# Cross attention with 16-wide heads: the score matmuls read 16 and 17 partitions instead of 32

## The chip, the cores and the metric

The kernel runs on one core of a Trainium2 chip. Its time is the device time of one execution in microseconds (us); three executions gave 3005.41 us as the median, 3002.06 the lowest and 3006.02 the highest. TensorE multiplies (PE in the rows, PEld for its weight loads), VectorE is DVE, ScalarE is ACT, GpSimd is POOL, SyncE is SP.

## The reference

Two decoder layers on `x` of shape (4, 512, 256). The first has a Mamba and attention block, a cross attention with 16 heads of 64, and a switch of 8 experts; the second a block attention with rotary embedding, a cross attention with 16 heads of 16, and 16 experts with chosen tokens. The change is in the second cross attention alone:

```python
H = N_HEADS                      # 16
E = D // H                       # 256 // 16 = 16
q = (Q @ Wq + bq).reshape(B, L, H, E)
k = (K @ Wk + bk).reshape(B, S, H, E)
v = (V @ Wv + bv).reshape(B, S, H, E)
scale = 1.0 / np.sqrt(E)
scores = jnp.einsum('blhe,bshe->bhls', q, k)
A = jax.nn.softmax(scale * scores, axis=-1)
out = jnp.einsum('bhls,bshd->blhd', A, v).reshape(B, L, H * E)
return out @ We + be
```

Here 4 batch elements, 512 queries and 512 keys. The sum that gives a score runs over 16 numbers.

## The kernel before, in words

Everything is float32 in one SBUF arena, and the order on each engine is written out by hand with semaphores. The phases of the second layer run batch element by batch element: block attention, cross attention, router input.

For the cross attention the queries and keys lie transposed in `q4` and `k4`, each 128 partitions by 4 groups by 512 positions. A group holds four heads, one at each of the start partitions 0, 32, 64 and 96 (`32 * j`). A head has 16 numbers (`LE`), so it fills 16 of its 32 partitions. The weights and the bias are laid out with zeros behind each head (`heads` in `_lay_out`), so partitions 16 to 31 of a head are zero, with one exception: `vecs[LE::32, V_BK:V_BK + 4] = 1.0` makes partition 16 of every key head 1. Partition 16 of the query head is zero at first; later the negative maximum of each query's scores is added there, so that the second product gives score minus maximum.

TensorE computes the scores twice.

- `scores_for_max(u)` (L1224), u from 0 to 63: for one head and 128 queries the scores against all 512 keys, 128 x 512 in PSUM. VectorE takes the negative maximum of each row of it (`row_max`, L2253 for the first 16, L2256 for the others). The first 16 tiles use banks 4 to 7, the others rotate over banks 1 to 3 and wait until VectorE has drained the bank (`LBM.fill`).
- `rows_of_max(g)` (L1235) transposes the maxima of a group, and VectorE adds them to `q4` (`add_rows`, L2260).
- `scores_less_max(v)` (L1246), v from 0 to 31: for two heads and 128 keys the scores of all 512 queries, two banks. ScalarE takes the exponential of both at once, 128 x 1024 (L1755).
- `weigh_heads(v)` (L1256), at every second v: the sum over keys of weights times values, four 128-row, 32-column matmuls side by side.

The loop over v issues `scores_less_max(v + 1)`, then two tiles of `scores_for_max` while there are any left (24 are ahead of the loop, so they last for 20 of the 32 steps), now and then a transpose (L1235, L1265, L1273), and at odd v `weigh_heads`. Of the texts below, a "pair of steps" is two turns of this loop, from one `weigh_heads` to the next.

Two neighbouring calls name other start partitions, so their matmuls fall into other strips of the array. `block_scores` of the block attention (L1137) already reads 16 partitions at each start, with 64 columns of weights.

Of the kernel before, what the change touches and what calls it, by code (L numbers as in the profile page):

```python
# [7 lines left out]
P = 128  # L8
# [11 lines left out]
LH, LE, BLK = 16, 16, 64  # L20
# [117 lines left out]
def decoder_program(nc, A, out):  # L138
# [5 lines left out]
    with ctx:  # L144
# [17 lines left out]
        def take(*shape, at=None):  # L162
            n = int(np.prod(shape))
            o = top[0] if at is None else at
            if at is None:
                top[0] += n
                assert top[0] <= WORDS, top[0]
            v = arena[:, o:o + n]
            if len(shape) == 2:
                v = v.rearrange("p (a b) -> p a b", a=shape[0])  # L170
            if len(shape) == 3:
                v = v.rearrange("p (a b c) -> p a b c", a=shape[0], b=shape[1])
            return v
# [142 lines left out]
        q4, k4 = take(4, L, at=scores_at), take(4, L, at=scores_at + 4 * L)  # L316
# [30 lines left out]
        bank = [psum[:, i, :] for i in range(8)]  # L347
# [288 lines left out]
        def _(pe):  # L636
            mm, transpose = nc.tensor.matmul, nc.tensor.transpose

            def acc(dst, pairs):

                for i, (w, x) in enumerate(pairs):
                    r = mm(dst, w, x, start=i == 0, stop=i == len(pairs) - 1)  # L642
                return r
# [47 lines left out]
            for s in range(B + 2):  # L691
# [18 lines left out]
                if 0 <= b3:  # L710
                    wa(a_delta, 1, b3)
                    mm(bank[6], ones1[32:33, :], a_bc[32:33, :], start=True, stop=True).then_inc(a_turned.sem, 1)
                    for q in range(NC):
                        r = transpose(bank[7][:, 32 * q:32 * q + 32], a_bc[0:32, q * P:(q + 1) * P], ident[0:32, 0:32])
# [3 lines left out]
                if b1 < B:  # L718
                    wa(a_roots, KD, b1)
                    for c in range(NC):  # L720
                        r = acc(bank[5][:, c:c + 1], [(sq[:, k, c * P:(c + 1) * P], mean1[:, 0:1]) for k in range(KD)])
# [4 lines left out]
                if b1 < B:  # L726
                    for half, f, n in ((0, a_r0, 1), (1, a_r1, 5)):
# [3 lines left out]
                        for c in range(NC):  # L731
                            r = mm(bank[4 + half][:, c * P:(c + 1) * P], f[:, c:c + 1].broadcast_to([P, P]), ident,
                                   start=True, stop=True)
# [9 lines left out]
            for b in range(B):  # L743
                def w(s, n):
                    pe.wait_ge(s.sem, s.at(n, b))
# [66 lines left out]
                for i, k in enumerate(Y_ORDER):  # L812
                    w(yz_ready, max(i + 1, 2))
                    for m in range(KD):
                        r = mm(tiles[m], w_out[:, k, m * P:(m + 1) * P], dl[:, k, :], start=i == 0, stop=i == KI - 1)
# [16 lines left out]
                t = LA.fill(pe, b, "v", 0)  # L832
                for c in range(NC):
                    r = acc(t[:, c * P:(c + 1) * P], [(xn[:, k, c * P:(c + 1) * P], w_v[:, k, :]) for k in range(KD)])
# [66 lines left out]
                for m in range(2):  # L901
                    t = LV.fill(pe, b, "down", m)
# [59 lines left out]
                for k in range(8):  # L962
# [3 lines left out]
                    for m in range(KD):  # L966
                        r = mm(tiles[m], w_xo[:, k, m * P:(m + 1) * P], xqT[:, k, :], start=k == 0, stop=k == 7)
# [10 lines left out]
                for half in range(2):  # L978
                    t = LA.fill(pe, b, "xn", half)
                    for c in (2 * half, 2 * half + 1):  # L980
                        for k in range(KD):
                            o = (c % 2) * D + k * P
                            r = transpose(t[:, o:o + P], xn[:, k, c * P:(c + 1) * P], ident)
                    r.then_inc(LA.full.sem, 1)
                t = LV.fill(pe, b, "logit", 0)
                for c in range(NC):
                    r = acc(t[:, c * E0:(c + 1) * E0], [(xn[:, k, c * P:(c + 1) * P], w_r0[:, k, :]) for k in range(KD)])
# [17 lines left out]
            for n in range(NT0):  # L1005
                i, j = n // 2, n % 2
                pe.wait_ge(ld_t[j].sem, ld_t[j].at(ld_t[j].per, i))
                pe.wait_ge(g_sb.sem, g_sb.at(j, i))
                for m in range(KH):
                    r = acc(bank[4 * j + 1 + m // 4][:, (m % 4) * P:(m % 4 + 1) * P],  # L1010
                            [(w1b[j][:, k, m * P:(m + 1) * P], xg0T[j][:, k, :]) for k in range(KD)])
# [7 lines left out]
                for m in range(KH):  # L1019
                    if m % 4 == 0:  # L1020
                        pe.wait_ge(hm_sb.sem, hm_sb.at(2 * j + 1 + m // 4, i))
                    r = mm(y, h0T[j][:, m, :], w2b[j][:, m, :], start=False, stop=m == KH - 1)
# [82 lines left out]
            for b in range(B):  # L1105
# [6 lines left out]
                for i in range(2):  # L1112
                    t = LBA.fill(pe, 0, f"v2_{b}", i)
                    for c in range(2):
                        o = (2 * i + c) * P
                        r = acc(t[:, c * D:(c + 1) * D], [(xn[:, k, o:o + P], w_v1[:, k, :]) for k in range(KD)])
                    r.then_inc(LBA.full.sem, 1)
                pe.wait_ge(ld_cB.sem, ld_cB.at(16, b))
                for i in range(2):
                    t = LBV.fill(pe, 0, f"yv{b}", i)  # L1120
                    for c in range(2):
                        r = acc(t[:, c * D:(c + 1) * D],
                                [(ctxB[:, k, (2 * i + c) * P:(2 * i + c + 1) * P], w_yv[:, k, :]) for k in range(KD)])
# [91 lines left out]
                def scores_for_max(u):  # L1215

                    g, qc, j = u // LH, u // 4 % NC, u % 4
                    if u < LH:
                        if u >= 4:
                            w(s1_max, u - 3)  # L1220
                        t = bank[4 + j]
                    else:
                        t = LBM.fill(pe, b, ("max", u))
                    mm(t, q4[32 * j:32 * j + 32, g, qc * P:(qc + 1) * P], k4[32 * j:32 * j + 32, g, :],  # L1224
                       start=True, stop=True).then_inc((s1_full if u < LH else LBM.full).sem, 1)

                def rows_of_max(g):
# [10 lines left out]
                def scores_less_max(v):  # L1238

                    g, kc, j0 = v // 8, v // 2 % NC, 2 * (v % 2)  # L1240
                    if v % 8 == 0:
                        w(LBM.drained, LBM.upto(("row", g)))
                    if v >= 2:
                        w(p1_ready, v - 1)
                    for j in (j0, j0 + 1):
                        r = mm(bank[4 + 2 * (v % 2) + j % 2], k4[32 * j:32 * j + 32, g, kc * P:(kc + 1) * P],  # L1246
                               q4[32 * j:32 * j + 32, g, :], start=True, stop=True)
                    r.then_inc(s2_full.sem, 1)

                def weigh_heads(v):  # L1250
# [25 lines left out]
                for qc in range(NC):  # L1276
                    if qc == 0:
                        act_has(f"yq{b}", 1)
                    if qc >= 2:
                        project(LBA, f"yq{b}", qc, w_yq, xn)  # L1280
                    for u in range(NC * qc, NC * (qc + 1)):
                        scores_for_max(u)
                act_has(f"yq{b}", 4)
                scores_for_max(16)
                scores_for_max(17)
                rows_of_max(0)
                for u in range(18, MAX_AHEAD):
                    scores_for_max(u)
                scores_less_max(0)
                for v in range(V1):  # L1290
                    g, i = v // 8, v % 8
                    if v + 1 < V1:
                        scores_less_max(v + 1)
                    for u in range(MAX_AHEAD + 2 * v, min(MAX_AHEAD + 2 * v + 2, U1)):
                        scores_for_max(u)
                    if i == 3 and g > 0:
                        flip(g - 1)
                    if i == 5 and g < 3:
                        rows_of_max(g + 1)
                    if i == 6 and g == 2:  # L1300
                        flip_back(0)
                    if v % 2 == 1:
                        weigh_heads(v)
# [4 lines left out]
                for k in range(KD):  # L1308
# [5 lines left out]
                    for m in range(KD):  # L1314
                        r = mm(tiles[m], w_ye[:, k, m * P:(m + 1) * P], oTb[:, k, :], start=k == 0, stop=k == KD - 1)
# [19 lines left out]
                for half in range(2):  # L1335
                    t = LBA.fill(pe, 0, f"xn{b}", half)
                    for c in (2 * half, 2 * half + 1):
                        for k in range(KD):
                            o = (c % 2) * D + k * P
                            r = transpose(t[:, o:o + P], xnf[b][:, k, c * P:(c + 1) * P], ident)  # L1340
                    r.then_inc(LBA.full.sem, 1)
                t = LBV.fill(pe, 0, f"logit{b}", 0)
                for c in range(NC):
                    r = acc(t[:, c * E1:(c + 1) * E1], [(xnf[b][:, k, c * P:(c + 1) * P], w_r1[:, k, :]) for k in range(KD)])
# [8 lines left out]
            for i in range(15):  # L1353
                for c in range(CH):
                    if c % (CH // 2) == 0:
                        pe.wait_ge(cnt_ready.sem, cnt_ready.at(2 * c // CH + 1, i))
                    r = mm(bank[0][:, 0:3 * E1], ones16, ge[:, c, :], start=c == 0, stop=c == CH - 1)
# [40 lines left out]
            for n in range(E1):  # L1398
                j, more = n % 2, n + 1 < E1
                pe.wait_ge(ld_e[j].sem, ld_e[j].at(48, n // 2))  # L1400
                pe.wait_ge(xe_sb.sem, xe_sb.at(1, n))
                for m in range(KH):
                    if m >= 3:
                        pe.wait_ge(he_ready.sem, he_ready.at(m - 2, n))
                    t = bank[3 + m % 3]
# [7 lines left out]
                for hf in range(2):  # L1413
                    for k in range(KH):
                        if hf == 0 and k >= KH - 3:
                            pe.wait_ge(he_ready.sem, he_ready.at(k + 1, n))
                        r = mm(bank[6 + hf][:, 0:D], h1[:, k, hf * P:(hf + 1) * P], wdb[j][:, k, :],  # L1417
                               start=k == 0, stop=k == KH - 1)
# [1222 lines left out]
```

## Time and profile before

| | |
|---|---|
| median of three runs | 3005.41 us |
| the profiled execution's own time | 3005.41 us |
| its span, first to last instruction | 3003.6 us |
| granted TensorE clock, mean over the span | 0.928 |
| TensorE (PE) busy | 2674.7 us, 89% |
| VectorE busy | 1450.4 us, 48% |
| ScalarE busy | 1085.8 us, 36% |
| GpSimd busy | 682.3 us, 23% |

Busy time is the time in which at least one instruction of an engine runs, so matmuls that run side by side count once. The granted clock is a share of 2.4 GHz: 1.00 is 2.4 GHz and 0.50 is 1.2 GHz; values between them are means over a stretch that has both. Each float32 matmul and each of its weight loads leaves two records. A tile such as 32*128 is rows (partitions read) by columns of weights.

The kernel's phases can be told by the lines that run in them; the second cross attention's matmuls run from 1837.0 to 2513.3 us, in four stretches of 94 to 104 us with block attention and other work between them.

### The profile page before, as it was taken

How to read it: one execution, taken by the hardware profiler on the slowest of the kernel's cores; microseconds unless marked ns; L12 is line 12 of the kernel's file. 1: busy time of each engine (PE TensorE's matmuls, PEld its weight loads, DVE VectorE, ACT ScalarE, POOL GpSimd, SP SyncE). 2: the span in 40 equal slices, each digit the busy share in tenths (PEclk: the TensorE clock that was granted, in tenths of full speed). 3: DMA queues.
4: the chain of work that ended last, by engine and by line, in shares of the span. 5: the costliest groups of instructions: out<-in, count | busy, mean ns of one | idle time of the engine just before them, and what ended most of it. 6: DMA issues, size and time to landing. Idle time of an engine off the chain costs nothing. (4 is left out here: it accounts for less than half of the span.)

```text
span 3003.6 us, 40190 instructions
## 1 busy us (share of the span) xinstructions
PE 2674.7 (89%) x16417; PEld 1586.3 (53%) x16417; DVE 1450.4 (48%) x2233; ACT 1085.8 (36%) x1885; POOL 682.3 (23%) x364
## 2 busy tenths in 40 slices
PE   7679999999999999999959969989989898699997
PEld 4255534754275425653248844453552543487776
DVE  5565346832875366733711135445444553644432
ACT  4673245622563255523412223343434433011111
POOL 0255034900663055702520020000000000022222
PEclk8889999999999999999969977998989998799999
DMA  5540002100030003100059810010100102044442
GB/s 193 215 163 22 0 1 109 44 1 0 7 138 8 1 1 118 35 0 1 8 209 348 324 45 8 8 29 8 22 22 1 22 8 87 17 150 149 168 163 67
DMA packets 62127, 219.26 MB, mean 73 GB/s; under 512 B 12293, under 2 KB 28122, under 8 KB 45178
## 3 DMA queue, kind: packets, MB, share of 16 engines
q1 hardware_dynamic: 45802, 187.39, 17.3%
q0 software_dynamic: 9568, 18.75, 2.5%
q10 hardware_dynamic: 6576, 10.57, 1.0%
q8 instruction: 130, 2.13, 0.3%
q14 instruction: 51, 0.42, 0.0%
HBM read 172.50 MB, written 39.99 MB: 71 GB/s over the span
## 5 line engine op out<-in xcount | busy, mean ns | idle before, releaser
L642 PE MATMUL psum<-arena 128*128 128x256 f32 (+7 forms) x4224 | 1109.0, 414 | 65.4 <-ACT arena L1500 11.5
L642 PEld LDWEIGHTS psum<-arena 128*128 128x128 f32 (+1 forms) x4224 | 690.4, 199 | 433.9 <-issue 320.3
L2460 POOL TENSOR_TENSOR arena<-arena 128x1024 f32<-128x1024 f32 x128 | 300.1, 2386 | 111.7 <-DVE arena L1963 96.4
L1963 DVE TENSOR_TENSOR_SCAN arena<-arena,psum 128x512 f32<-128x512 f32 x256 | 291.5, 1201 | 26.3 <-PE psum L783 18.1
L783 PEld LDWEIGHTS psum<-arena 128*128 128x128 f32 x2048 | 243.0, 198 | 47.6 <-ACT arena L1530 40.3
L783 PE MATMUL psum<-arena 128*128 128x128 f32 x2048 | 253.7, 283 | 1.9 <-issue 1.9
L2495 POOL DMA_INDIRECT arena<-xn,arena x32 | 31.6, 989 | 921.8 <-DVE arena L2402 870.6
L2467 POOL TENSOR_TENSOR arena<-arena 128x1024 f32<-128x1024 f32 x32 | 76.0, 2376 | 654.6 <-ACT arena L1618 654.6
L2057 DVE SCALAR_TENSOR_TENSOR arena<-psum,arena 128x1024 f32<-128x1024 f32 x128 | 156.9, 1244 | 80.4 <-PE psum L928 80.1
L1618 ACT ACTIVATE arena<-arena 128x1024 f32<-128x1024 f32 x128 | 146.7, 1146 | 110.1 <-DVE arena L2057 109.9
L1224 PE MATMUL psum<-arena 32*128 32x512 f32 x512 | 179.4, 699 | 3.1 <-DVE arena L2253 3.1
L1755 ACT ACTIVATE arena<-psum 128x1024 f32<-128x1024 f32 x128 | 125.0, 1022 | 113.8 <-PE psum L1246 113.8
L1795 ACT ACTIVATE arena<-psum 128x256 f32<-128x256 f32 x128 | 49.2, 384 | 319.8 <-PE psum L642 315.3
L1523 ACT ACTIVATE arena<-arena 128x512 f32<-128x512 f32 x256 | 162.9, 708 | 0.0
L2256 DVE TENSOR_REDUCE arena<-psum 128x1 f32<-128x512 f32 x192 | 123.5, 686 | 71.8 <-PE psum L1224 71.1
L2471 POOL TENSOR_TENSOR arena<-arena 128x1024 f32<-128x1024 f32 x64 | 151.4, 2365 | 10.1 <-ACT arena L1618 1.2
L939 PE MATMUL psum<-arena 128*64 128x512 f32 x512 | 138.2, 617 | 15.5 <-ACT arena L1618 7.4
L928 PE MATMUL psum<-arena 64*128 64x512 f32 x512 | 142.5, 638 | 2.7 <-ACT arena L1596 2.7
L2041 DVE RECIPROCAL arena<-arena 128x256 f32<-128x256 f32 x64 | 110.9, 1743 | 46.1 <-ACT arena L1610 46.1
L1246 PE MATMUL psum<-arena 32*128 32x512 f32 x512 | 127.6, 669 | 3.7 <-ACT arena L1755 3.7
L1417 PE MATMUL psum<-arena 128*128 128x256 f32 x512 | 117.0, 380 | 0.0
L1530 ACT ACTIVATE arena<-arena 128x128 f32<-128x128 f32 x256 | 81.5, 390 | 82.7 <-PE psum L783 60.4
(289 smaller groups left out, 2985.3 us busy)
## 6 DMA issues: line engine op xcount, KB each, us to landing
arena<-in_W SPq DMA_DIRECT2D x46, 1024.0 KB
arena<-c_rows SPq DMA_DIRECT2D x32, 512.0 KB, 3.7
arena<-in_Wg SPq DMA_DIRECT2D x16, 1024.0 KB
arena<-in_Wu SPq DMA_DIRECT2D x16, 1024.0 KB
arena<-in_Wd SPq DMA_DIRECT2D x16, 1024.0 KB
arena<-in_xT SPq DMA_DIRECT2D x8, 512.0 KB, 5.4
zs_all<-arena SPq DMA_DIRECT2D x4, 1024.0 KB, 3.9
ut_all<-arena SPq DMA_DIRECT2D x4, 1024.0 KB, 8.8
```

Source lines behind the costliest of these rows:

```text
L642: r = mm(dst, w, x, start=i == 0, stop=i == len(pairs) - 1)
L783: r = mm(bank[4 + c][:, q * P:(q + 1) * P], duT[:, q, c * P:(c + 1) * P], diag[n % 2][:, q, :], start=True, stop=True)
L928: i = mm(bank[2 + 2 * (u % SBUFS) + r], xkT[64 * r:64 * r + 64, hp, kc * P:(kc + 1) * P], xqT[64 * r:64 * r + 64, hp, :], start=True, stop ...
L939: i = mm(bank[0][64 * r:64 * r + 64, :], v1[:, kc, 2 * hp + r, :], t2[u % TBUFS][:, r, :], start=kc == 0, stop=kc == NC - 1)
L1224: mm(t, q4[32 * j:32 * j + 32, g, qc * P:(qc + 1) * P], k4[32 * j:32 * j + 32, g, :], start=True, stop=True).then_inc((s1_full if u < LH e ...
L1246: r = mm(bank[4 + 2 * (v % 2) + j % 2], k4[32 * j:32 * j + 32, g, kc * P:(kc + 1) * P], q4[32 * j:32 * j + 32, g, :], start=True, stop=True)
L1523: A_(dA[n % 2][:, c, :], dl[:, c, :], ACT.Exp, scale=aneg[:, c, n:n + 1]).then_inc(dA_ready.sem, 1)
L1618: A_(t2[u % TBUFS], rl[u % RBUFS], ACT.Square, scale=0.125, bias=vec[:, V_NB:V_NB + 1])\
L1963: V.tensor_tensor_scan(hs[n % 3][:, c, :], dA[n % 2][:, c, :], bank[4 + c], 0.0, ALU.mult, ALU.add)\
L2057: V.scalar_tensor_tensor(rl[u % RBUFS], t, minus_nb8, bound[:, kc, :].unsqueeze(1).broadcast_to([P, 2, L]), ALU.max, ALU.min).then_inc(rel ...
L2460: nc.gpsimd.tensor_tensor(h, h, c_all[:, n % CBUFS, :].unsqueeze(1).broadcast_to([P, 2, L]), ALU.mult)\
L2471: nc.gpsimd.tensor_tensor(t, t, t2[kc], ALU.add).then_inc(tsum_step.sem, 1)
```

## The change

Both score products read fewer partitions of each head. The first reads the head's 16 numbers, `32 * j` to `32 * j + LE`. The second reads 17, the 16 numbers and the partition with the 1 of the keys and the negative maximum of the queries. The products that are no longer summed are zeros: partitions 17 to 31 hold zeros, and in the first product partition 16 of the queries is still zero. Start partitions, columns, banks, waits, order and all other instructions stay.

```diff
-                    mm(t, q4[32 * j:32 * j + 32, g, qc * P:(qc + 1) * P], k4[32 * j:32 * j + 32, g, :],
+                    mm(t, q4[32 * j:32 * j + LE, g, qc * P:(qc + 1) * P], k4[32 * j:32 * j + LE, g, :],
                        start=True, stop=True).then_inc((s1_full if u < LH else LBM.full).sem, 1)
...
-                        r = mm(bank[4 + 2 * (v % 2) + j % 2], k4[32 * j:32 * j + 32, g, kc * P:(kc + 1) * P],
-                               q4[32 * j:32 * j + 32, g, :], start=True, stop=True)
+                        r = mm(bank[4 + 2 * (v % 2) + j % 2], k4[32 * j:32 * j + LE + 1, g, kc * P:(kc + 1) * P],
+                               q4[32 * j:32 * j + LE + 1, g, :], start=True, stop=True)
```

## Rows read from the trace of the kernel before

**Rows 1.** The page, head and part 1: busy us (share) and instructions.

```profile
span 3003.6 us, 40190 instructions
...
PE 2674.7 (89%) x16417; PEld 1586.3 (53%) x16417; DVE 1450.4 (48%) x2233; ACT 1085.8 (36%) x1885; POOL 682.3 (23%) x364
```

**Rows 2.** Windows: length, busy PE, PEld, DVE, ACT, POOL (instructions), granted clock, DMA.

```profile
1830.00:1924.00 94.00, 85.74 (x452) 30.77 (x451) 47.01 (x76) 38.80 (x43) 0.00 (x0) 0.93 0.02 6
...
2420.00:2518.00 98.00, 88.44 (x467) 31.44 (x466) 48.30 (x80) 40.39 (x45) 0.00 (x0) 0.95 0.00 1
sum 400.00, PE 364.77 PEld 134.55 DVE 194.54 ACT 164.05 POOL 0.00; mean PE 91.19 PEld 33.64 DVE 48.63 ACT 41.01 POOL 0.00
```

**Rows 3.** Windows inside the first stretch, the same columns.

```profile
1846.00:1850.00 4.00, 2.61 (x14) 0.85 (x12) 3.49 (x7) 0.69 (x1) 0.00 (x0) 1.00 0.00 0
1850.00:1863.00 13.00, 11.98 (x40) 6.21 (x44) 7.60 (x13) 3.66 (x4) 0.00 (x0) 0.51 0.00 1
1863.00:1902.00 39.00, 38.12 (x229) 11.67 (x221) 25.87 (x42) 19.23 (x21) 0.00 (x0) 0.99 0.00 0
1902.00:1924.00 22.00, 17.79 (x121) 5.58 (x122) 2.75 (x6) 11.79 (x13) 0.00 (x0) 1.00 0.00 1
```

**Rows 4.** Waits, 1862 to 1902: who waited for whom, us, times, longest.

```profile
ACT arena L1755 <- PE psum L1246: 18.1, 10, 2.7
DVE arena L2256 <- PE psum L1224: 14.8, 10, 2.1
```

**Rows 5.** Timeline, PE, second stretch: start us, us, instructions, [idle before <-releaser].

```profile
2052.90 1.22 PE L1246 MATMUL psum<-arena 32*128 32x512 f32 x1
...
2057.93 1.22 PE L1246 MATMUL psum<-arena 32*128 32x512 f32 x2 [0.70 <-ACT arena L1755]
...
2059.95 1.94 PE L1256 MATMUL psum<-arena 128*32 128x512 f32 x8
2061.82 0.73 PE L1246 MATMUL psum<-arena 32*128 32x512 f32 x2
...
2063.82 1.12 PE L1224 MATMUL psum<-arena 32*128 32x512 f32 x2
2064.87 1.07 PE L1256 MATMUL psum<-arena 128*32 128x512 f32 x8
2065.87 0.70 PE L1246 MATMUL psum<-arena 32*128 32x512 f32 x2
```

**Rows 6.** Timeline, PE, end of the first stretch.

```profile
1912.75 1.07 PE L1256 MATMUL psum<-arena 128*32 128x512 f32 x8 [0.93 <-ACT arena L1755]
...
1916.00 1.07 PE L1256 MATMUL psum<-arena 128*32 128x512 f32 x8 [0.52 <-ACT arena L1755]
```

**Rows 7.** Single lines: records, duration ns min/median/max, first and last start, form.

```profile
L1224 PEld LDWEIGHTS psum<-arena x512: 181/184/333, 1837.0 to 2490.5; 32*128 32x128 f32 x171
L1224 PE MATMUL psum<-arena x512: 585/589/1217, 1837.0 to 2490.9; 32*128 32x512 f32 x171
...
L712 PE MATMUL psum<-arena x8: 588/640/692, 56.8 to 153.8; 1*128 1x512 f32 x8
...
L967 PE MATMUL psum<-arena x128: 590/592/697, 485.3 to 1493.1; 128*128 128x512 f32 x128
...
L1137 PEld LDWEIGHTS psum<-arena x1024: 127/131/227, 1782.3 to 2386.0; 16*64 16x64 f32 x171
...
L1165 PEld LDWEIGHTS psum<-arena x1024: 129/135/228, 1790.8 to 2404.4; 64*64 64x64 f32 x171
```

**Rows 8.** Groups by form: busy us, mean ns | idle before, releasers.

```profile
L642 PE MATMUL psum<-arena 128*128 128x512 f32 x1280 | 611.8, 626 | 38.6 <-ACT arena L1500 11.5 <-DMA arena<-in_xT 7.2 <-DVE arena L1815 5.3
...
L642 PE MATMUL psum<-arena 128*33 128x512 f32 x32 | 16.2, 651 | 10.8 <-ACT arena L1506 10.8
```

**Rows 9.** Timeline, PE: eight records of L1224, 64 of L1137.

```profile
1836.96 1.14 PE L1224 MATMUL psum<-arena 32*128 32x512 f32 x8
...
1782.32 0.91 PE L1137 MATMUL psum<-arena 16*64 16x64 f32 x64 [1.42 <-DMA arena<-arena]
```

## The prediction

> **What bounds the kernel now.** I read the page's first part first: TensorE is busy for 2674.7 of 3003.6 us, 89% [rows 1]. So a change on TensorE could reach the end, if it makes its work shorter or longer. Then I asked for the four stretches in which the second cross attention runs, one for each batch element [rows 2]: 400 us in all, TensorE busy 364.77 us of them, VectorE 194.54, ScalarE 164.05. These are the only stretches the change touches; the reader should see that they are 13% of the span, and that TensorE leads in all four.
>
> Inside one of them the loop over steps has two halves. From 1863 to 1902 us TensorE is busy 38.12 of 39 us, with its clock at 0.99 [rows 3]; here both pieces run, the scores for the maximum (L1224) and the scores of the softmax (L1246). The list of waits of about that stretch (1862 to 1902) says who waits for whom: ScalarE's exponentials wait 18.1 us for L1246 and VectorE's maxima 14.8 us for L1224, the two longest entries of the list [rows 4]. TensorE ends the waits. From 1902 to 1924 us the maxima are done, TensorE is busy only 17.79 of 22 us, and a pair of steps takes 3.25 us (1912.75 to 1916.00), with up to 0.93 us idle for ScalarE's exponential [rows 6]. In the first half a pair of steps takes 4.05 us (2061.82 to 2065.87 at the full clock): 3.05 us for 16 records of the two changed lines, 1.00 us for eight of L1256 [rows 5].
>
> How to count: each float32 matmul of the program leaves two records, so 256 matmuls of each changed line are 512 records each.
>
> **The change part by part.** It removes no instruction, adds none and moves none. Semaphores and waits stay where they are. 256 matmuls of L1224 read 16 partitions of both operands where they read 32, and 256 of L1246 read 17. Sizes along the free axis stay: 128 columns of weights, 512 moving columns. The start partitions stay at 0, 32, 64 and 96. The question is therefore whether one such instruction gets cheaper with fewer rows, and whether four of them still run side by side.
>
> Term 1, a matmul's own time. The trace has 512-column float32 matmuls of three heights. Their shortest records are 588 ns with 1 row, 585 ns with 32 and 590 ns with 128 [rows 7]. From 128 rows to 1 there is nothing to gain: 5 ns, and the sign is not even steady. I take 0 for 32 to 16 or 17 rows. The bound on the other side comes from a size that is no multiple of 32: the 33-column matmul of L642 has a mean of 651 ns against 626 for the 128-column one [rows 8]. These means mix both clock levels, so 25 ns is an upper bound. If it held for the 17 rows of L1246, a pair of steps has eight such records, four of them one behind the other at most since they come in pairs side by side, 4 x 25 = 0.1 us, or 0.2 us if none shares; 16 pairs in four batch elements make 64 x 0.2 = 13 us at the most.
>
> Term 2, the weight loads. L1224's load has a median of 184 ns with 32 rows. With 64 columns, where the trace has two heights, 16 rows take 131 ns (L1137) and 64 rows 135 (L1165) [rows 7]. So 48 rows fewer are worth 4 ns, and 16 rows fewer perhaps 1.3 ns. The loads lie under running matmuls, in the steady loop nearly all of them: busy 11.67 us of weight load beside 38.12 us of matmul [rows 3]. Exposed are those behind a wait, one for ScalarE's and one for VectorE's hand-over in each of 32 steps and four batch elements: 256 x 1.3 ns = 0.3 us. If all 1024 loads counted with 4 ns each, it would be 4 us. I take 0. The Trainium skill (TensorE: Matmul & The Clock Gate, section LDWEIGHTS) says that a load goes by its columns and not by its rows at all; by that rule term 2 is exactly zero, while the trace shows those 4 ns. By the page nothing is left of rival C below; by the trace a few ns are.
>
> Term 3, side by side. Eight records of L1224 at four start partitions take 1.14 us together where one alone takes 0.59 [rows 9]: the four row strips work at once. That short tiles keep this is shown by L1137: 64 records with 16 rows, also starting at 0, 32, 64 and 96, take 0.91 us together [rows 9], 14 ns each, where one weight load alone takes 131 ns. I take 0 for this term.
>
> Other engines: VectorE still takes maxima over 128x512 in PSUM, ScalarE still takes exponentials over 128x1024; neither sees the height of the product. The DMAs are not touched.
>
> Sum: the profiled execution took 3005.41 us, which is also the median of the three runs (3002.06 to 3006.02); its span is 3003.6 and 1.8 us lie around it. 3005.41 + 0 + 0 + 0 = 3005 us. The bounds of the terms are -4 and +13 us.
>
> **The rivals.** A, slower: the clock. Even now the clock is not always up: in the first of the four stretches the granted clock is 0.51 from 1850 to 1863 us, after 4 us in which TensorE was busy 2.61 us at full clock, with L1224 [rows 3]. In the loop behind it the clock stayed up. No row here has 16-row tiles over a long stretch; if they do not hold the clock as the 32-row tiles do, it is down in the whole loop. The price from the rows at either level: at half clock eight records take 2.02 us (2057.93 to 2059.95) and L1256 takes 1.87 us (to 2061.82) [rows 5]; a pair of steps is 2 x 2.02 + 1.87 = 5.91 us against 4.05. With the slower first pair (2052.90 to 2057.93 is 5.03 us, plus 1.87) it is 6.90. That is 1.86 to 2.85 us more in each of ten pairs. In the last six, 2.02 + 1.87 us plus nothing to 0.93 us of wait stand against 3.25 [rows 6]: 0.64 to 1.57 more. Per batch element 22.4 to 37.9 us, four of them 90 to 152, the middle 121 us: 3126 us. For it speaks the dip itself. Against it: the clock also held at 1.00 from 1902 to 1924 us [rows 3], where half of the attention's records are short tiles and TensorE idles a fifth of the time; and L1137 shows that a 16-row tile works in its strip as a 32-row one does, so nothing but the height written in the instruction changes. It decides from the point at which the clock stays at half over more than the first dozen us of a stretch. I give it 13%.
>
> B, slower: two heights. In the loop 16-row and 17-row tiles now alternate. If these were different arrangements of the array, L1224 and L1246 would no longer run beside each other. Then in each pair of steps the 16 records go two at a time, in eight rounds; a round of 512 columns costs 0.50 us (L1256 does its eight records, four at a time, in two rounds of 1.00 us together [rows 5]). That is 4.0 us against 3.05, 0.95 more in 40 pairs: 38 us, 3043 us. A related rule stands in the Trainium skill (TensorEngine Tiling (Array Packing), Key Properties): a change of the tiling mode, not of the tile alone, drains the engine. By it, were 16 and 17 rows two modes, B would come; were both the 32-row mode, nothing would. In this trace L1256 (128*32) starts 1.05 us after the last two L1224 records whose own time is 1.12 us [rows 5], so even between two visibly different shapes no gap is seen. 2%.
>
> C, faster: a shorter tile frees something, a few ns in every hand-over. Term 2 bounds it at 4 us, 3001 us, which is not beyond 0.2%. A real gain would need a lower latency than rows 7 show for a single row. 6% for anything more than that, up to 10 us.
>
> **How the numbers follow.** A measurement of this kernel tells about 0.2%, 6 us, from no change. Forecast (no change): 79%. A 13%, B 2%, C 6%. Of the forecast's share I put 1 point each to faster and slower, for a drift between runs. That gives faster 7%, same 77%, slower 16%. The time is 3005 us. The range takes the terms' bounds, -4 and +13, and the spread of the three runs, about 4 us, at its lower end together with part of C: 2996 to 3018 us. Left out are A and B, 15%, and the far end of C. The likeliest case alone would be 3000 to 3010.
>
> **What would show it.** In the new profile L1224 and L1246 appear as 16*128 and 17*128 tiles, 512 records each, with shortest durations of 585 ns within 3 ns, and loads near 184 ns: terms 1 and 2. The pair of steps stays at 4.05 us at full clock, with both lines' records running over each other: term 3 and B. The four stretches keep their 400 us in all, and the granted clock in the loop stays above 0.9: A. Wrong I am if the loop shows 0.5 over most of its length, if the two lines follow each other without overlap, or if a record of either line is shorter by tens of ns.

## The result, and the profile after

The changed kernel is slower: 3112.74 us, the median of four runs (3097.73 to 3140.54), against 3003.86 us, the median of four runs of the kernel before (3002.06 to 3006.02). The ratio is 1.0372, with a 95% interval from 1.0299 to 1.0447. The forecast was no change, 3005 us, with a range of 2996 to 3018. What came is rival A, which had been given 13% and a price of 3126 us.

The first look goes to the page of the changed kernel: its head, part 1 (busy us, share, instructions) and the clock line of part 2, one digit for each fortieth of the span.

```profile
span 3121.5 us, 40190 instructions
...
PE 2789.4 (89%) x16417; PEld 1618.8 (52%) x16417; DVE 1454.4 (47%) x2233; ACT 1090.8 (35%) x1885; POOL 682.2 (22%) x364
...
PEclk9889999999999999999699765886987977799999
```

The clock line of the kernel before:

```profile
PEclk8889999999999999999969977998989998799999
```

The numbers of instructions are those of [rows 1], and VectorE, ScalarE and GpSimd work as long as before, within 5 us. TensorE is busy 114.7 us longer (2789.4 against 2674.7) with the same 16417 matmuls, and its clock line has a five, three sixes and five sevens in its second half, where the kernel before has one six and three sevens. A busy engine that needs longer for the same number of instructions has got slower ones; the lines by form say which. The columns are busy us, mean ns of one record, idle time before. First the kernel before, then the changed kernel.

```profile
L783 PE MATMUL psum<-arena 128*128 128x128 f32 x2048 | 253.7, 283 | 1.9 <-issue 1.9
L1224 PE MATMUL psum<-arena 32*128 32x512 f32 x512 | 179.4, 699 | 3.1 <-DVE arena L2253 3.1
...
L1246 PE MATMUL psum<-arena 32*128 32x512 f32 x512 | 127.6, 669 | 3.7 <-ACT arena L1755 3.7
...
L1256 PE MATMUL psum<-arena 128*32 128x512 f32 x512 | 72.4, 639 | 16.8 <-ACT arena L1755 16.8
```

```profile
L783 PE MATMUL psum<-arena 128*128 128x128 f32 x2048 | 253.4, 283 | 1.9 <-issue 1.9
L1224 PE MATMUL psum<-arena 16*128 16x512 f32 x512 | 241.5, 953 | 3.1 <-DVE arena L2253 3.1
L1246 PE MATMUL psum<-arena 17*128 17x512 f32 x512 | 189.9, 944 | 2.8 <-ACT arena L1755 2.8
...
L1256 PE MATMUL psum<-arena 128*32 128x512 f32 x512 | 104.9, 905 | 16.1 <-ACT arena L1755 16.0
```

L1256, which the change does not touch, has gone from a mean of 639 ns to 905, nearly as much as the two changed lines; L783, which runs in another phase, has 283 as before. So it is not the 16-row instruction that is slow but the stretch in which it runs. The four passes of the cross attention, cut from the first L1224 to the last L1256, show the granted clock in the column ahead of the two last (DMA share and GB/s). First the kernel before, cut the same way, then the changed kernel.

```profile
1837.00:1923.00 86.00, 77.74 (x425) 26.91 (x424) 45.79 (x75) 36.37 (x39) 0.00 (x0) 0.92 0.00 1
...
sum 347.20, PE 313.26 PEld 107.27 DVE 183.06 ACT 145.48 POOL 0.00; mean PE 78.32 PEld 26.82 DVE 45.77 ACT 36.37 POOL 0.00
```

```profile
1842.90:1970.30 127.40, 119.87 (x425) 38.33 (x424) 47.04 (x75) 37.38 (x39) 0.00 (x0) 0.54 0.00 0
2079.90:2189.70 109.80, 101.53 (x421) 34.26 (x424) 46.65 (x75) 37.16 (x39) 0.00 (x0) 0.67 0.00 1
2298.40:2408.20 109.80, 101.52 (x421) 34.19 (x424) 46.65 (x75) 37.16 (x39) 0.00 (x0) 0.67 0.00 1
2516.90:2626.70 109.80, 101.53 (x425) 34.18 (x424) 46.66 (x75) 37.16 (x39) 0.00 (x0) 0.67 0.00 1
sum 456.80, PE 424.45 PEld 140.95 DVE 187.00 ACT 148.86 POOL 0.00; mean PE 106.11 PEld 35.24 DVE 46.75 ACT 37.21 POOL 0.00
```

The passes grew from 347.2 to 456.8 us, by 109.6. The profiled execution took 3123.31 us, 117.9 more than before; the other 8.3 us of its span lie outside the passes (2664.7 against 2656.4). Nothing ties them to the change: the same rest was 2654.4 to 2665.7 us in the experiments below, in no order of heights, and 2665.7 in the fastest of them. Within a pass the clock was granted at one of two levels, so the time at half clock is 2 x (1 - granted clock) x length. Summed over the four passes it is 59 us before and 335 us after.

The timeline of TensorE in the changed kernel shows one pair of steps at each level (start, us, instructions).

```profile
1885.64 1.94 PE L1256 MATMUL psum<-arena 128*32 128x512 f32 x8
1887.50 1.22 PE L1246 MATMUL psum<-arena 17*128 17x512 f32 x2
1887.52 1.22 PE L1224 MATMUL psum<-arena 16*128 16x512 f32 x2
...
1892.42 1.94 PE L1256 MATMUL psum<-arena 128*32 128x512 f32 x8
...
2155.88 1.07 PE L1256 MATMUL psum<-arena 128*32 128x512 f32 x8
2156.88 0.70 PE L1246 MATMUL psum<-arena 17*128 17x512 f32 x2
2156.89 0.70 PE L1224 MATMUL psum<-arena 16*128 16x512 f32 x2
...
2159.89 1.66 PE L1256 MATMUL psum<-arena 128*32 128x512 f32 x8
```

At half clock a pair takes 6.78 us (1885.64 to 1892.42), at full clock 4.01 us (2155.88 to 2159.89), against 4.05 before [rows 5]. At either level L1246 and L1224 start 10 to 20 ns apart and run over each other. The single lines of the changed kernel (records: duration min/median/max) close the point:

```profile
L1224 PEld LDWEIGHTS psum<-arena x512: 181/283/333, 1842.9 to 2601.5; 16*128 16x128 f32 x171
L1224 PE MATMUL psum<-arena x512: 585/1056/1218, 1842.9 to 2602.4; 16*128 16x512 f32 x171
...
L1246 PE MATMUL psum<-arena x512: 585/1056/1218, 1864.0 to 2624.5; 17*128 17x512 f32 x171
```

The shortest records are 585 ns, as with 32 rows [rows 7]; the median has moved to the half-clock duration.

### The profile page after: what moved, and what is told of

The parts are those of the page before. It is cut to its first block and busy times, and to the rows that moved or that the text cites. A ratio compares the mean times of both kernels' runs of the same rounds, so it can differ in the third digit from the quotient of the medians.

```text
span 3121.5 us, 40190 instructions
## 1 busy us (share of the span) xinstructions
PE 2789.4 (89%) x16417; PEld 1618.8 (52%) x16417; DVE 1454.4 (47%) x2233; ACT 1090.8 (35%) x1885; POOL 682.2 (22%) x364
## 5 line engine op out<-in xcount | busy, mean ns | idle before, releaser
L642 PE MATMUL psum<-arena 128*128 128x256 f32 (+7 forms) x4224 | 1112.6, 415 | 68.1 <-ACT arena L1500 11.5
L642 PEld LDWEIGHTS psum<-arena 128*128 128x128 f32 (+1 forms) x4224 | 688.6, 199 | 440.6 <-issue 323.7
L783 PEld LDWEIGHTS psum<-arena 128*128 128x128 f32 x2048 | 242.9, 198 | 47.5 <-ACT arena L1530 40.3
L783 PE MATMUL psum<-arena 128*128 128x128 f32 x2048 | 253.4, 283 | 1.9 <-issue 1.9
L1224 PE MATMUL psum<-arena 16*128 16x512 f32 x512 | 241.5, 953 | 3.1 <-DVE arena L2253 3.1
L1246 PE MATMUL psum<-arena 17*128 17x512 f32 x512 | 189.9, 944 | 2.8 <-ACT arena L1755 2.8
L1224 PEld LDWEIGHTS psum<-arena 16*128 16x128 f32 x512 | 86.2, 275 | 90.0 <-issue 42.7
```

The lines of the kernel that those rows point to most:

```text
L783: r = mm(bank[4 + c][:, q * P:(q + 1) * P], duT[:, q, c * P:(c + 1) * P], diag[n % 2][:, q, :], start=True, stop=True)
L1224: mm(t, q4[32 * j:32 * j + LE, g, qc * P:(qc + 1) * P], k4[32 * j:32 * j + LE, g, :], start=True, stop=True).then_inc((s1_full if u < LH e ...
L1246: r = mm(bank[4 + 2 * (v % 2) + j % 2], k4[32 * j:32 * j + LE + 1, g, kc * P:(kc + 1) * P], q4[32 * j:32 * j + LE + 1, g, :], start=True, ...
```

## The experiments

The theory after the result: nothing is slower in the 16- and 17-row matmuls themselves; what they no longer do is hold TensorE's clock. Its rivals: each short height has a cost of its own; two different heights in one loop disturb each other; the odd 17 rows do. Ratios are to the kernel before on the same chip, with the 95% interval. Times in passes come from windows cut as above.

**One line at a time.** `max16` changes L1224 alone:

```diff
-                    mm(t, q4[32 * j:32 * j + 32, g, qc * P:(qc + 1) * P], k4[32 * j:32 * j + 32, g, :],
+                    mm(t, q4[32 * j:32 * j + LE, g, qc * P:(qc + 1) * P], k4[32 * j:32 * j + LE, g, :],
```

> Only the scores for the maximum (L1224) read 16 partitions; the softmax scores (L1246) read 32 as before. Theory, the clock: the height written in the instruction decides whether the loop holds full clock. With half of the short tiles at 32 the loop still starts at half clock after the head (as before), stays there for some pairs of steps (6.8 us against 4.05) until the transposes of a group come, and then holds full clock: 3015 to 3045 us. Rival 1, a 16-row matmul is slow by itself or each height costs for its own part: half of the 109 us, about 3058. Rival 2, two different heights in one loop: here 16 and 32 alternate, so as slow as the changed kernel, about 3113.

Measured: 3018.57 us, ratio 1.0048 (1.0030 to 1.0065).

`sc17` changes L1246 alone:

```diff
-                        r = mm(bank[4 + 2 * (v % 2) + j % 2], k4[32 * j:32 * j + 32, g, kc * P:(kc + 1) * P],
-                               q4[32 * j:32 * j + 32, g, :], start=True, stop=True)
+                        r = mm(bank[4 + 2 * (v % 2) + j % 2], k4[32 * j:32 * j + LE + 1, g, kc * P:(kc + 1) * P],
+                               q4[32 * j:32 * j + LE + 1, g, :], start=True, stop=True)
```

> Only the softmax scores (L1246) read 17 partitions; L1224 reads 32 as before. Theory, the clock: first half of the loop as in max16, and the second half, where only L1246 and L1256 are left, loses its cushion too: 3015 to 3065 us. Rival 1, cost per instruction: the other half of the 109 us, about 3058; rival 2, two heights alternating: about 3113; rival 3, the odd 17 rows alone are the cause: about 3113 here and 3005 in max16.

Measured: 3015.11 us, ratio 1.0045 (1.0026 to 1.0065).

Half the change costs about 0.5%, both halves 3.7%. That the parts don't add up rules out a cost per instruction, which would have put each near 3058; and 32 beside 16 and 32 beside 17 are two heights in one loop without harm. A fall of the clock can behave so: with one of the two lines at 32 rows a pass keeps 0.87 to 0.91. Where the 0.5% lies is read from a pass cut in three: the head until the first L1246, the first half of the loop until the last L1224, and the second half. First the second pass of the kernel before, then the second pass of `max16`, which its third and fourth repeat (89.2 us each):

```profile
2033.00:2052.90 19.90, 17.43 (x59) 7.22 (x59) 13.51 (x22) 2.06 (x3) 0.00 (x0) 0.80 0.00 1
2052.90:2098.20 45.30, 44.59 (x253) 15.00 (x250) 28.12 (x46) 22.25 (x24) 0.00 (x0) 0.90 0.00 1
2098.20:2120.60 22.40, 17.32 (x114) 5.11 (x116) 4.06 (x9) 12.05 (x13) 0.00 (x0) 1.00 0.00 1
```

```profile
2036.60:2056.20 19.60, 17.13 (x58) 7.37 (x58) 13.52 (x22) 2.06 (x3) 0.00 (x0) 0.81 0.00 1
2056.20:2101.80 45.60, 44.89 (x254) 15.20 (x250) 28.16 (x46) 22.28 (x24) 0.00 (x0) 0.90 0.00 1
2101.80:2125.80 24.00, 18.91 (x116) 5.63 (x116) 4.04 (x9) 12.03 (x13) 0.00 (x0) 0.93 0.00 1
```

Head and first half of the loop are nearly the same, against what was expected (some pairs more at half clock); 1.6 us are lost in the second half, where the clock dips. In the kernel before the head is at 0.80 in the second and third pass and at 0.86 and 0.95 in the first and fourth, and the second half is below 1.00 in the third pass alone (0.92). In `max16` the head is at 0.74 to 0.81 and the second half at 0.93 in all four. So dips that came in some passes before now come in every one; a pass takes 89.6 us on average, against 86.8.

**One height for both lines.** `both24`, `both20` and `both17` write `32 * j + 24`, `+ 20` and `+ 17` in all four places:

```diff
-                    mm(t, q4[32 * j:32 * j + 32, g, qc * P:(qc + 1) * P], k4[32 * j:32 * j + 32, g, :],
+                    mm(t, q4[32 * j:32 * j + 24, g, qc * P:(qc + 1) * P], k4[32 * j:32 * j + 24, g, :],
...
-                        r = mm(bank[4 + 2 * (v % 2) + j % 2], k4[32 * j:32 * j + 32, g, kc * P:(kc + 1) * P],
-                               q4[32 * j:32 * j + 32, g, :], start=True, stop=True)
+                        r = mm(bank[4 + 2 * (v % 2) + j % 2], k4[32 * j:32 * j + 24, g, kc * P:(kc + 1) * P],
+                               q4[32 * j:32 * j + 24, g, :], start=True, stop=True)
```

> Both lines read 24 partitions, so one height only and no odd one. Theory, the clock: between 32 and 16 rows, the loop holds full clock once it has it, but comes back to it later than before: 3015 to 3050 us, with the low clock at the start of each loop. Rival 2 (two heights) and rival 3 (odd 17): no change, 3004. A rule that counts 32-row strips: no change, 3004.

Measured: 3014.65 us, ratio 1.0043 (1.0028 to 1.0058).

> Both lines read 20 partitions. With 24 the two lines cost 10 us, with 16 and 17 together 105 to 109. Theory: a fall like a step and not like a slope, since a loop at half clock also fills the array less per time; 20 rows lie on one side or the other, or the four passes differ: either 3014 to 3030 (holds full clock once it has it) or 3060 to 3115. A cost in proportion to the rows left out would give 3050 to 3085 from a line through 32, 24 and 17 rows only if its slope changed at 24; a straight line through 32 and 17 (109 us) would have given 58 at 24 and is out already.

Measured: 3075.38 us (3053.31 to 3095.93), ratio 1.0225 (1.0159 to 1.0291).

> Both lines read 17 partitions: one height, but odd. Theory, the clock follows the heights written in the instructions: as the changed kernel within 15 us, 3095 to 3120. Rival 2, that the mixture of 16 and 17 is the cause: back near 3004 to 3015.

Measured: 3098.47 us, ratio 1.0321 (1.0288 to 1.0355).

`both17` has one height and costs about what 16 and 17 cost together, so neither the mixture nor an oddity of 17 beside 16 is the cause. `both24` and `both20` have neither a mixture nor an odd height, and fill the same number of 32-row strips as before; that both are slower rules out a count of strips as well. From 32 over 24 to 20 and 17 rows the loss is 0, 10, 68 and 91 us over the runs of before on the same chip: it starts late and then rises fast. The time of `both20` alone would also fit a cost in proportion (3050 to 3085 us), which the expectation names beside its own 3060 to 3115. The four passes of `both20`, the same columns as above, show why one run differs from the next:

```profile
1841.20:1949.10 107.90, 99.64 (x422) 33.69 (x424) 46.72 (x75) 37.02 (x39) 0.00 (x0) 0.69 0.00 0
2061.50:2167.40 105.90, 97.64 (x423) 32.98 (x424) 46.53 (x75) 37.01 (x39) 0.00 (x0) 0.71 0.00 1
2276.20:2369.50 93.30, 85.06 (x425) 29.12 (x424) 46.02 (x75) 36.59 (x39) 0.00 (x0) 0.84 0.00 1
2478.00:2581.20 103.20, 94.94 (x425) 32.02 (x424) 46.35 (x75) 36.91 (x39) 0.00 (x0) 0.74 0.00 1
```

The same instructions in the same order take 93.3 us in one pass and 107.9 in another, with the clock at 0.84 and 0.69. ScalarE is busy 37 us in each. When the full clock is won back differs from pass to pass, and the time of the pass follows.

**Extra work that holds the clock.** If the clock is the cause, more matmuls could make the kernel faster. `stir` is a bf16 matmul of constants (`ident16`, and `three16`, a view of three constant tiles) into a bank that the next real matmul overwrites (`start=True`), so nothing of the result changes.

```diff
+        three16 = arena[:, C_COLS + V_COLS + P:C_COLS + V_COLS + P + 3 * P // 2].bitcast(bf16)
...
+                def stir(dst, n, lo=0, hi=P):
+
+                    mm(dst[:, 0:n], ident16[lo:hi, :], three16[lo:hi, 0:n], start=True, stop=True)
...
+                    if 4 <= u < MAX_AHEAD:
+                        for i in range(2 if u < LH else 1):
+                            stir(t, 384, 32 * j, 32 * j + 32)
...
-                    if g == 0:
-                        w(s1_max, LH)
-                    else:
+                    if g > 0:
                         w(LBM.drained, LBM.upto(("max", LH * g + LH - 1)))
                     t = LBM.fill(pe, b, ("row", g))
+                    if g == 0:
+                        for i in range(4):
+                            stir(t, 384)
+                        w(s1_max, LH)
```

That is the work of the head: it stands ahead of the maxima's tiles u = 4 to 23, and in the place where TensorE waits for VectorE's first 16 maxima. `before_head` adds it to the kernel before.

> The kernel before (32 rows) with extra matmuls in the head of each pass only: bf16 ones in the same strip ahead of the tiles u = 4 to 23, and four full-height ones while TensorE waits for the maxima; each writes what the next real matmul overwrites. Theory, the clock: the half-clock piece of about 13 us at head and start of the loop goes, a pair at its start takes 4.05 us instead of 5.9 to 6.9: 2975 to 2998 us. Without the clock: the same or up to 10 us longer, 3004 to 3014.

Measured: 2994.51 us against 3007.90, ratio 0.9951 (0.9932 to 0.9970). Its passes:

```profile
1844.30:1928.30 84.00, 76.14 (x461) 27.04 (x460) 45.72 (x75) 36.36 (x39) 0.00 (x0) 0.98 0.00 1
2037.10:2119.50 82.40, 74.55 (x458) 26.63 (x460) 45.71 (x75) 36.36 (x39) 0.00 (x0) 1.00 0.00 1
2228.30:2310.70 82.40, 74.56 (x461) 26.62 (x460) 45.70 (x75) 36.36 (x39) 0.00 (x0) 1.00 0.00 1
2419.50:2501.90 82.40, 74.56 (x461) 26.59 (x460) 45.72 (x75) 36.36 (x39) 0.00 (x0) 1.00 0.00 1
```

The clock is at 1.00 in three passes and 0.98 in the first. 36 matmuls more in each pass (461 records against 425), and TensorE's busy time is shorter, 299.8 us in the four passes against 313.3. The passes take 331.2 us instead of 347.2. This is the kernel that beats both.

`before_row` keeps only the four full-height ones ahead of the first transposes.

> The kernel before (32 rows) with only the four full-height extra matmuls ahead of the first transposes of maxima, none ahead of the head's tiles. Asks which part of the extra head work earns the 10 to 13 us. Theory: the clock falls in the second half of the head, where the wait for the maxima is; if these four alone hold it, 2990 to 2998; if the tiles before it already let it fall, 3000 to 3007.

Measured: 3000.06 us, ratio 0.9979 (0.9967 to 0.9991); passes 338.4 us, 34 us of them at half clock. That is the lower edge of the expectation's second case. A little over half of the gain comes from these 16 matmuls of the whole program (347.2 to 338.4 of 347.2 to 331.2).

`after_head` adds the head's work to the changed kernel.

> The changed kernel (16 and 17 rows) with the extra matmuls of the head only. Theory, the clock: if low clock is only inherited from the head (a state that the loop keeps because slower matmuls fill the array less per time), the loop starts at full clock and keeps it: 2980 to 3010 us. Otherwise 16 and 17 rows cannot hold the clock even from full clock, it falls within the first few pairs and stays: 3080 to 3115 us. I expect the second, with 3 to 1.

Measured: 3107.75 us (3096.80 to 3117.53), ratio 1.0344 (1.0314 to 1.0373). The extra work does not hold the whole head at full clock here (19.5 us at 0.90 in the second pass), but its last 10 us are, and then the clock falls at the start of the loop. Two windows of the second pass, the end of the head and what follows:

```profile
2055.00:2064.50 9.50, 8.72 (x59) 4.44 (x59) 7.02 (x12) 1.37 (x2) 0.00 (x0) 0.98 0.00 0
2065.00:2088.00 23.00, 22.74 (x86) 8.65 (x89) 11.39 (x18) 8.34 (x8) 0.00 (x0) 0.51 0.00 1
```

So the low clock is not merely handed down from the head: with 16 and 17 rows it falls in the loop, from full clock too.

`both24_head` adds it to `both24`.

> 24 rows in both lines, with the extra matmuls of the head as in the kernel before with head work (2994.5). Theory: 24 rows cost only the low clock that they inherit at the start; with the head held at full clock they cost nothing: within 5 us of 2994. If 24 rows have a cost of their own in the loop: 3000 to 3010.

Measured: 3016.24 us, ratio 1.0023 (1.0010 to 1.0037). The expectation of 2994 missed. Its passes take 354.5 us with 64 us at half clock, so with 24 rows the same extra work no longer holds the clock. Its first and second head show how far the expectation was tested:

```profile
1838.60:1859.50 20.90, 19.35 (x93) 9.12 (x93) 13.76 (x22) 2.06 (x3) 0.00 (x0) 0.83 0.00 1
2037.90:2055.70 17.80, 16.25 (x93) 8.01 (x93) 13.51 (x22) 2.06 (x3) 0.00 (x0) 1.00 0.00 1
```

Only the second head was at full clock; in the other three it was 0.83 to 0.87. I had taken 24 rows to be free once the head is held. In the one pass that meets the condition they are not: it took 86.0 us at 0.95, against 82.4 at 1.00 with 32 rows.

`after_stir` adds to `after_head` two full-height extra matmuls in each step of the loop:

```diff
+                    for j in (j0, j0 + 1):
+                        stir(bank[4 + 2 * (v % 2) + j % 2], 384)
                     for j in (j0, j0 + 1):
                         r = mm(bank[4 + 2 * (v % 2) + j % 2], k4[32 * j:32 * j + LE + 1, g, kc * P:(kc + 1) * P],
```

> The changed kernel (16 and 17 rows) with extra matmuls that only keep the array busy: full-height bf16 matmuls of 384 columns, two ahead of each step's scores and four where the engine waits for the maxima, and short ones ahead of the head's tiles. They write into the bank that the next real matmul overwrites, so nothing else changes. Theory, the clock: full clock through the four passes, a pair of steps at 4.05 us plus 4 x 0.16 us of extra work: 2995 to 3035 us in spite of more work. Any rival without the clock (short tiles slow by themselves, heights, strips): more work makes it longer than 3113 us, about 3140.

Measured: 3109.61 us, ratio 1.0356 (1.0338 to 1.0374). Neither number of the expectation: it is not faster, and not longer than the changed kernel either. The second pass, cut into head, first half of the loop and second half, for the changed kernel and then for `after_stir`, shows two opposite answers:

```profile
2079.90:2099.60 19.70, 17.23 (x58) 7.42 (x58) 13.52 (x22) 2.06 (x3) 0.00 (x0) 0.81 0.00 1
2099.60:2165.40 65.80, 65.09 (x253) 21.29 (x250) 29.03 (x46) 22.71 (x24) 0.00 (x0) 0.55 0.00 0
2165.40:2189.70 24.30, 19.21 (x114) 5.55 (x116) 4.10 (x8) 12.38 (x13) 0.00 (x0) 0.90 0.00 1
```

```profile
2055.40:2077.80 22.40, 20.85 (x100) 9.42 (x100) 15.47 (x25) 2.06 (x3) 0.00 (x0) 0.84 0.00 1
2077.80:2127.80 50.00, 50.00 (x289) 14.89 (x288) 26.30 (x43) 22.95 (x23) 0.00 (x0) 0.90 0.00 1
2127.80:2172.70 44.90, 42.71 (x143) 10.87 (x138) 4.03 (x8) 12.88 (x13) 0.00 (x0) 0.58 0.00 0
```

In the first half of the loop 16 and 17 rows with extra work hold 0.90 and take 50.0 us instead of 65.8, though TensorE has 36 records more to run. A pair there takes 4.44 us (from one `weigh_heads` to the next, 2100.45 and 2104.89 us). In the second half, where L1224 has ended, the clock falls all the same and 24.3 us become 44.9; the fourth pass took the same 117.3 us. The first pass, cut the same way, did not stay down:

```profile
1842.10:1865.90 23.80, 22.25 (x100) 10.01 (x99) 15.77 (x25) 2.06 (x3) 0.00 (x0) 0.78 0.00 1
1865.90:1916.10 50.20, 50.20 (x289) 14.88 (x288) 26.30 (x43) 22.95 (x23) 0.00 (x0) 0.90 0.00 1
1916.10:1945.20 29.10, 26.91 (x139) 7.71 (x138) 4.03 (x8) 12.87 (x13) 0.00 (x0) 0.94 0.00 1
```

The third pass is like it (103.6 us at 0.88). So the extra work does in the first half what the theory says. In the second half the same instructions gave 0.94 in one pass and 0.58 in another, while the changed kernel without the extra work had 0.90 in the pass shown: there the theory did not foretell the outcome, and no run shows why the clock stays down in two passes of four. Those two, and the extra work itself, give the gain back.

**All kernels on one line.** The time of the four passes against their time at half clock:

| kernel | rows, L1224 / L1246 | passes, us | at half clock, us | from the line, us |
|---|---|---|---|---|
| before_head | 32 / 32 | 331.2 | 3 | 331 |
| before_row | 32 / 32 | 338.4 | 34 | 343 |
| before | 32 / 32 | 347.2 | 59 | 352 |
| both24_head | 24 / 24 | 354.5 | 64 | 354 |
| sc17 | 32 / 17 | 354.7 | 78 | 360 |
| max16 | 16 / 32 | 358.4 | 83 | 361 |
| both24 | 24 / 24 | 358.4 | 83 | 361 |
| both20 | 20 / 20 | 410.3 | 212 | 410 |
| both17 | 17 / 17 | 431.0 | 268 | 432 |
| after_head | 16 / 17 | 438.3 | 278 | 435 |
| after | 16 / 17 | 456.8 | 335 | 457 |
| after_stir | 16 / 17 | 441.3 | 158 | 390 |

The line is drawn through the first and the changed kernel: (456.8 - 331.2) / (335 - 3) = 0.38 us lost for each us at half clock. The nine kernels between stand within 6 us of it, whatever their heights: the height matters through the clock, and in no other way that these runs can tell. `after_stir` stands 51 us above, which is its extra work: against `max16`, whose first half has as much half clock, its first half is 4.4 us longer; its head is 3 us longer than that of `after_head` (22.4 against 19.5 us); its second half is 5 us longer than that of `max16` where both are at 0.93 to 0.94 (29.1 against 24.0), and 10 us longer than the changed kernel's in its first pass (44.9 at 0.58 against 35.0 at 0.50). As an estimate that is 12 to 17 us in each of four passes, 50 to 70 in all; the 51 stand at the lower end.

## Why the prediction was wrong

It failed at one step, the choice between the forecast and rival A; the terms of the sum held.

- Term 1, a matmul's own time, taken as 0: right. The shortest records are 585 ns at 16, 17 and 32 rows. Its upper bound of 25 ns was no bound: the 33 of L642 are columns and not rows, and a difference of two means that mix clock levels can lie on either side. Term 2, the loads: the shortest is 181 ns at 16 and at 32 rows, so the few ns of rival C are not there. Term 3, side by side: right, a pair of steps at full clock takes 4.01 us.
- Rival B, two heights that don't run together: excluded by the same pair and by `both17`. By the Trainium skill's rule on tiling modes, cited there (TensorEngine Tiling (Array Packing), Key Properties), the trace agrees with the second case: 16-row and 17-row tiles that alternate at these start partitions start 10 to 20 ns apart, with no gap between them.
- Rival A, the clock: this came. The step that failed is the sentence "L1137 shows that a 16-row tile works in its strip as a 32-row one does, so nothing but the height written in the instruction changes". It is true of the time of one instruction and says nothing of the clock, where just this height counts: 32, 24, 20, 17 rows of which 15, 7, 3 and 0 hold nothing but zeros, so the numbers multiplied are the same, and the passes take 347, 358, 410 and 431 us. The second argument against A, that the clock stayed at 1.00 from 1902 to 1924 us [rows 3], was drawn from 32-row tiles and could not speak for 16-row ones. What should have weighed more is the dip of 1850 to 1863 us [rows 3]: 32-row tiles already lose the clock in this phase now and then, so there was little reason to trust tiles of half the height to hold it. No row had 16-row tiles over a long stretch (L1137's last 0.91 us a time), so the trace left the case open; 13% was too little for it, and the range ended at 3018 where the case was priced at 3126.
- A's price: 90 to 152 us, middle 121; measured 108.9 between the medians, 109.6 in the passes of the profile. Of its parts, a pair of the first half was put at 5.91 to 6.90 us and took 6.78. A pair of the second half was put at 0.64 to 1.57 us over 3.25; at half clock in the first pass it took 5.07 us, 1.82 over, as the timeline of the changed kernel shows in the two starts of L1256:

```profile
1964.34 1.94 PE L1256 MATMUL psum<-arena 128*32 128x512 f32 x8 [1.11 <-ACT arena L1755]
...
1969.41 1.94 PE L1256 MATMUL psum<-arena 128*32 128x512 f32 x8 [1.12 <-ACT arena L1755]
```

  Against that, only the first pass was at half clock to its end, which is what the price assumed of all four. It grew by 41.4 us, beyond the 22.4 to 37.9 of the price. The second pass came back to full clock at 2152 us, near the end of the first half, fell again at 2160 and was back from 2170 on; it grew by 22.2, and the third and fourth by 21.0 and 25.0. The sum, 109.6, lies well inside the price of 90 to 152, but one pass above the price and three at its lower end make it up; that it came so near the middle is luck.
- "The point from which it decides", half clock beyond the first dozen us, was the right thing to look at: 84 us on average in each pass.
- The Trainium skill's rule that a load goes by its columns (TensorE: Matmul & The Clock Gate, section LDWEIGHTS) agrees with the shortest loads, 181 ns at 16 and at 32 rows. The same page says in Part 1 that idling throttles the clock and activity releases it; the wait in the head agrees with it, where four extra matmuls in each pass took the time at half clock from 59 to 34 us (`before_row`). The first half of the changed kernel's loop does not, if the busy share of the profile is taken for activity: TensorE was busy 65.09 of 65.8 us there and had a granted clock of 0.55.

What stays open: why the same instructions regain full clock early in one pass and late or not at all in the next (`both20`, `after_head`, `after_stir`), and how the clock would answer in a loop with other neighbours than L1256. That fewer rows lower the granted clock here is shown; by what rule the chip grants it is not.

## What to carry to other kernels

Rows that a matmul reads for nothing cost no time of its own, and leaving them out can cost the clock: where small tiles fill a loop, look at the granted clock in the windows before trimming them, and price the loop at both levels. A stretch of the trace that already dips to half clock is a warning, and an opportunity: a few cheap extra matmuls in the engine's waits brought 0.5% here. When both halves of a change cost 0.5% alone and 3.7% together, look for a level that falls and not for a cost per instruction. Compare such kernels over all their passes: one pass alone can show a difference that the other three do not have.

## What the runs showed of the hardware

- In this loop full clock is lost by writing fewer rows into a matmul, with the same nonzero products: 0.90 to 0.94 in a pass with 32 rows, 0.87 to 0.89 with 24, 0.69 to 0.84 with 20, 0.54 and 0.67 with 16 and 17.
- Passes with the same instructions took between 93.3 and 107.9 us in a single execution (`both20`), with no difference in the rows but the stretch at half clock.
- More matmuls can mean less busy time: 461 records in 76.14 us against 425 in 77.74 in the first pass.
